# Basis blocks loaded and rounded over 112, 80 or 128 rows instead of 128

**Profiler page.** The page is one execution under the profiler, slowest core; times in us unless marked ns, Lnnn a source line. Parts: engine busy times, 40 slices in busy tenths (PEclk is TensorE's granted clock), DMA queues, the critical chain, the costliest instruction groups (busy, mean ns, idle before and its releaser), DMA issues. The chain is left out here.

```text
span 1149.1 us, 25891 instructions; the slowest of 8 cores (1128.1 to 1149.1 us)
## 1 busy us (share of the span) xinstructions
PE 968.4 (84%) x7464; PEld 865.1 (75%) x7464; DVE 652.2 (57%) x864; ACT 599.4 (52%) x912; POOL 428.8 (37%) x884
## 2 busy tenths in 40 slices
PE   4587599999288899999999687999999996787776
PEld 4586599998287899999999687999999996222222
DVE  3376576776033677777777243768777874222222
ACT  3265466665132566666666232667666663433333
POOL 0000000000255577776776255657767764000000
PEclk9798799999589899999999798999999998889999
DMA  9996299999877699999999775899999995999998
GB/s 232 255 267 168 86 342 342 341 331 337 244 229 212 164 261 262 273 240 267 269 262 263 220 234 155 226 259 273 266 262 269 272 264 156 304 325 304 315 305 246
DMA packets 130967, 295.88 MB, mean 257 GB/s; under 512 B 24324, under 2 KB 49503, under 8 KB 130816
## 3 DMA queue, kind: packets, MB, share of 16 engines
q1 hardware_dynamic: 123664, 269.26, 82.8%
q10 hardware_dynamic: 7168, 24.97, 7.3%
HBM read 201.17 MB, written 93.00 MB: 256 GB/s over the span
## 5 line engine op out<-in xcount | busy, mean ns | idle before, releaser
L554 PE MATMUL psC<-y_high,mat_high 128*128 128x256 f32 x1152 | 338.5, 294 | 21.8 <-POOL d_top L698 11.0
L554 PE MATMUL psC<-y_low,mat_high 128*128 128x256 f32 x1152 | 322.4, 280 | 0.0
L554 PE MATMUL psC<-y_high,mat_low 128*128 128x256 f32 x1152 | 322.0, 279 | 0.0
L638 DVE TENSOR_TENSOR y_low<-d,y_high 128x1024 fp32r<-128x1024 f32 x192 | 237.3, 1237 | 76.0 <-ACT y_high L598 66.3
L554 PEld LDWEIGHTS psC<-y_high,mat_high 128*128 128x128 f32 x1152 | 219.0, 190 | 25.7 <-issue 25.6
L554 PEld LDWEIGHTS psC<-y_high,mat_low 128*128 128x128 f32 x1152 | 219.9, 191 | 0.0
L554 PEld LDWEIGHTS psC<-y_low,mat_high 128*128 128x128 f32 x1152 | 218.2, 189 | 0.0
L598 ACT CAST y_high<-d 128x1024 fp32r<-128x1024 f32 x192 | 200.6, 1045 | 1.4 <-DMA d<-y_d 0.3
L756 PE MATMUL psD<-g,w_out 96*96 96x512 f32 x268 | 131.1, 639 | 46.8 <-ACT g L737 42.4
L612 ACT ACTIVATE shared<-psC 128x272 f32<-128x272 f32 x192 | 76.6, 399 | 179.7 <-DMA g_d<-shared 136.6
L540 PE MATMUL psC<-feat_high,y_low 128*128 128x192 f32 x432 | 108.3, 293 | 47.7 <-POOL y_low L682 47.5
(11 more groups left out here) (90 smaller groups left out, 1633.7 us busy)
## 6 DMA issues: line engine op xcount, KB each, us to landing
d<-y_d SPq DMA_DIRECT2D x384, 271.8 KB, 5.2
y_d<-y SPq DMA_DIRECT2D x64, 544.0 KB, 5.4
shared<-in_basis SPq DMA_DIRECT2D x108, 256.0 KB, 3.9
g<-g_d SPq DMA_DIRECT2D x33, 768.0 KB, 19.5
g_d<-shared SPq DMA_DIRECT2D x192, 104.0 KB
y_d<-y SPq DMA_DIRECT2D x64, 272.0 KB, 5.1
xp<-in_x_patches SPq DMA_DIRECT2D x17, 768.0 KB, 14.5
xr<-in_x_tiles SPq DMA_DIRECT2D x33, 384.0 KB, 16.6
```

The lines of the kernel that those rows point to most:

```text
L554: pe.matmul(out[:, j * NT:(j + NJ - 1) * NT], mat[mk][:, t // 2 % 2, start:start + 128], parts[yk][:, q % 2 * (NJ - 1) * NT:(q % 2 + 1) * ...
L638: v.tensor_tensor(split(y_low, t % L_RING), own_patches(t), split(y_high, t % H_RING).bitcast(F32), ALU.subtract).then_inc(low_set, 1)
```

**Starting point.**

| | us |
|---|---|
| median of 3 runs | 1146.43 |
| lowest, highest | 1144.82, 1148.71 |
| profiled execution: its own time | 1150.68 |
| its span, slowest core (core 7) | 1149.1 |
| spans of all cores | 1128.1 to 1149.1 |
| busy in the span: TensorE matmul, VectorE, ScalarE, GpSimd | 968.4, 652.2, 599.4, 428.8 |
| DMA moved | 295.88 MB, mean 257 GB/s |

**Computes.**

```python
x0 = x                                   # (4, 96, 256, 256), float32
x = gn(x)                                # group norm, 32 groups
x = einsum('oc,bchw->bohw', w_in, x)     # 96 -> 384 channels
xp = 8x8 patches of x
xf = rfft2(xp) * fft_filt
x = irfft2(xf, s=(8, 8)), patches put back
x12 = dwconv(x, w_dw)                    # depthwise 3x3
x1, x2 = x12[:, :192], x12[:, 192:]
x1_3 = relu(dwconv(x1, w_dw3))           # depthwise 3x3
x2_5 = relu(dwconv(x2, w_dw5))           # depthwise 5x5
x = gelu(x1_3) * x2_5
return x0 + einsum('oc,bchw->bohw', w_out, x)
```

**Patch.** The features of a group are packed: for each run of features the rounded parts and then the remainders, with no gap. The 28 blocks of rows 0 to 111 of a tile use features 0 to 48 only (98 rows, loaded as 112); the second group has 72 rows (loaded as 80). `rows(n)` gives how many rows of a block are loaded and rounded: 112 for 28 of the 54, 80 for 14, 128 for 12. Slots of the rounded ring are zeroed by GpSimd ahead of each stretch: all six before the first, partitions 96 to 127 before the second. Matmuls stay as they were, over 128 rows. Features and bases are packed alike, on the host.

```diff
-GROUP_P, GROUP_Q = range(0, 63), range(63, KFEAT)
+GROUPS_P, GROUPS_Q = ((0, 49), (49, 63)), ((63, 91), (91, KFEAT))
...
+        def rows(n):
+
+            k = n % BLOCKS
+            if k < SINGLE:
+                return 112 if k * PIECE < NROW else 80 if k * PIECE < NROW + NSIDE else 128
+            return 80 if (k - SINGLE) % 2 else 128
...
                 wait(sp, basis_cast, n - B_RING + 1)
-                sp.dma_start(basis[:, n % B_RING], io["basis"][n % BLOCKS]).then_inc(basis_in[n % B_RING], 16)
+                sp.dma_start(basis[0:rows(n), n % B_RING], io["basis"][n % BLOCKS][0:rows(n)]).then_inc(basis_in[n % B_RING], 16)
...
                     wait(pool, prod[1], t)
+                    for k in range(1 if t else C_RING):
+                        pool.memset(cast[96:128].bitcast(F32) if t else cast[:, k].bitcast(F32), 0.0).then_inc(emptied, 1)
+                    pool.wait_ge(emptied, C_RING + t // CHUNK)
                     for n in range(t // CHUNK * BLOCKS, (t // CHUNK + 1) * BLOCKS):
                         pool.wait_ge(basis_in[n % B_RING], 16 * (n // B_RING + 1))
 
                         wait(pool, made_ps, user(n - C_RING) + 1)
-                        pool.tensor_copy(cast[:, n % C_RING], basis[:, n % B_RING]).then_inc(basis_cast, 1)
+                        pool.tensor_copy(cast[0:rows(n), n % C_RING], basis[0:rows(n), n % B_RING]).then_inc(basis_cast, 1)
...
-    for h, group in enumerate((GROUP_P, GROUP_Q)):
-        out[..., h, 0:len(group)] = high[..., group.start:group.stop]
-        out[..., h, 64:64 + len(group)] = (a - high)[..., group.start:group.stop]
+    for h, groups in enumerate((GROUPS_P, GROUPS_Q)):
+        at = 0
+        for first, last in groups:
+            size = last - first
+            out[..., h, at:at + size] = high[..., first:last]
+            out[..., h, at + size:at + 2 * size] = (a - high)[..., first:last]
+            at += 2 * size
```

More of the change, by code:

```diff
@@ L423, in stage_conv @@
         cast = y_low[:].rearrange("p n s (h c f) -> p (n s h) c f", c=PIECE, f=128)
-        basis_cast = sem("basis_cast")
+        basis_cast, emptied = sem("basis_cast"), sem("emptied")
         clear = sem("clear_c")
@@ L885, in feature_rows @@
     out = np.zeros(a.shape[:-1] + (2, 128), np.float32)
-    for h, group in enumerate((GROUP_P, GROUP_Q)):
-        for at in (0, 64):
-            out[..., h, at:at + len(group)] = a[..., group.start:group.stop]
+    for h, groups in enumerate((GROUPS_P, GROUPS_Q)):
+        rows = [k for first, last in groups for k in 2 * list(range(first, last))]
+        out[..., h, 0:len(rows)] = a[..., rows]
     return out
```

**Outcome.** Run time went down by 0.84%.

The changed kernel took 1137.6 us (median of 4 runs, 1134.94 to 1140.01) against 1146.44 us before: a ratio of 0.9916 (95% interval 0.9888 to 0.9943), 8.8 us less by the medians.

A forecast was written before the change was run, and what follows sets the result against it. The prediction took two stretches of loading, rounding and multiplying 54 basis blocks, mostly bound by loading, to hold up the whole kernel. It summed 2 x 4 = 8 us of gain, memsets hidden, to 1138.5 us, range 1132 to 1145.

The forecast's parts named there:

- Loading bounds most of the stretches: Two stretches, one ahead of each half of the 192 channel steps: basis loads set the pace, 1.1 us a block.
- a floor of 0.9 us a block: Both stretches: TensorE's eight matmuls a block, 0.11 us each, allow no block faster than 0.9 us.
- Some 4 us a stretch: Both stretches: gain taken as about two thirds of the some 6 us a stretch that bytes alone would give.
- A 112-row block would by bytes alone come every 0.96 us: Both stretches: time in proportion to bytes, 80-row blocks at the 0.9 us floor; some 6 us a stretch.
- Part of a load's latency is fixed: Basis loads in both stretches: part of the 3.9 us landing does not shrink with bytes, so less is gained.
- The first 18 us of the second stretch gain nothing: Start of the second stretch: TensorE works off a backlog, first at a granted clock of 0.59, so no gain.
- The memsets cost 2.7 us each and hide: Ahead of each stretch: 2.7 us each time, hidden under the 11.42 us wait for block 4 and 15.83 us wait.
- The way to the other side: Both stretches: smaller loads land no sooner, first memset delays TensorE 2.7 us; 1149 us; slower by over 0.3%: 0.05.

**Why the prediction was right, and where a term of it was not.**

The main cause of the measured 8.8 us: the basis loads carry 16% fewer bytes and so land sooner, which shortens the round trip that paces the two stretches in which the matrices are made. With the loads alone put back to 128 rows, and narrower casts, packing and memsets kept, the ratio to the kernel before was 1.0003 (0.9979 to 1.0027) instead of 0.9916.

- *Loading bounds most of the stretches, above a floor of 0.9 us a block set by the matmuls.* Right. With the kernel before, full loads and one more basis slot, the stretches were 6.1 and 6.4 us shorter and the ratio 0.9891 (0.9847 to 0.9934); on the slowest core TensorE did 80 to 88 matmuls in 10 us of the second stretch, where it had done 69 to 74.
- *Some 4 us a stretch, two thirds of what bytes alone would give.* The sum was right: 3.8 and 4.3 us (82.1 to 78.3 us, 77.0 to 72.7 us), 1137.6 us against the forecast 1138.5 us. It was so partly by luck, as two terms in it were off in opposite ways.
- *A 112-row block would by bytes alone come every 0.96 us instead of 1.1 us, an 80-row one at the floor of 0.9 us.* Two thirds of these steps are 2.6 us a stretch from the 28 blocks of 112 rows and 1.9 us from the 14 blocks of 80 rows. In the first stretch the 24 blocks of 112 rows behind the first four took 1.12 us each before (26.9 / 24) and 1.07 us after, a third of the step to 0.96 us and 1.2 us in all. The eight 80-row blocks in a row went from 1.12 to 0.89 us (8.9 to 7.1 us over eight), all the way to the floor, and in the second stretch from 1.15 to 0.95 us; the two parts with 80-row blocks gave 1.8 and 1.6 us in the first stretch. With only the 80-row blocks cut the stretches lost 2.7 and 2.9 us, with only the 112-row blocks 0.7 and 0.4 us, against full loads; in the time of the whole kernel it was 0.56% and 0.31%.
- *Part of a load's latency is fixed.* The landings bear this out: 3.9 us for 256 KB before, 3.6 us for 224 KB and 2.8 us for 160 KB in the changed kernel. From 1.1 us for 96 KB, an estimate of the part that does not shrink is 1.0 us. A slot's round trip is landing plus cast, and four share it. This gives estimates of (3.9 + 0.61) / 4 = 1.13 us a block before, (3.6 + 0.61) / 4 = 1.05 us for 112 rows and (2.8 + 0.61) / 4 = 0.85 us for 80 rows, less than the floor; for five slots and full loads (4.3 + 0.61) / 5 = 0.98 us, where 1.00 us was measured. The Trainium skill, DMA: Bandwidth & Descriptors, section "Anatomy of one DMA — SWDGE (gpsimd) path", puts a DMA's time at about 2.0 us fixed plus its bytes over 436 GB/s, for another issue path than this kernel's. An estimate by it would be 2.6 us for 256 KB and 2.4 us for 160 KB. The shortest landing in the trace of before, 2.7 us, is close to the first; the medians, 3.9 and 2.8 us, fell by 1.1 us and not by 0.2 us. Here the measurement decides. A landing also depends on the loads beside it: 160 KB took 2.6 us among its like and 3.1 us where every other load had 256 KB.
- *Why the 112-row blocks gave less than their bytes* is explained only in part. A fixed latency does not do it, as it takes the same share off both cuts. In the first stretch, between blocks 4 and 28, GpSimd waited 8.9 us for loads before and 8.1 us after, and beside that 2.8 and 2.6 us for TensorE (means of the cores), which smaller loads do not shorten. The rest is not shown, and may be the spread of single executions.
- *The first 18 us of the second stretch gain nothing, as TensorE works off a backlog.* Nearly: blocks 0 to 16 went from 17.9 to 17.2 us. But the sum took 4 us for this stretch too, with nothing off for its start, and it gave 4.3 us. In the changed kernel the granted clock was 0.70 in the first 10 us of that stretch (partly 1.2, partly 2.4 GHz), behind some 10 us without tile or basis matmuls, and then 1.00.
- *The memsets cost 2.7 us each and hide.* Right: 2.83 and 2.65 us. The first cast starts 2.9 us later, the fifth only 0.2 us later (19.9 against 19.7 us behind the stage's start), as it waits for a load either way. With the memsets done twice over the ratio was 0.9930 (0.9907 to 0.9954) instead of 0.9916, and the stretches 77.9 and 73.6 us instead of 78.3 and 72.7 us.
- *The way to the other side, landing times that are nearly all fixed,* did not come about: 160 KB landed in 2.8 us where 256 KB had taken 3.9 us.

What stays open: the profiled execution was 15.7 us shorter than that of before. On its slowest core 4.2 and 5.8 us of that are the two stretches; the rest, among it an earlier start of the third stage and 3.7 us in the tile steps between the stretches, has no counterpart in the change and is not explained by a run.

**What to carry to other kernels.**

Where loads go through a ring of slots and the DMA engines are not full, count the round trip: landing plus the consumer's work, over the number of slots, beside the floor of the engine that uses the data. Fewer bytes shorten only a part of the landing: 28 of 54 loads cut by an eighth were worth 0.4 to 1.6 us a stretch, 14 cut by three eighths 2.7 to 4.1 us, each less alone than on top of the other. One more slot was worth over 6 us with no byte saved, though landing grew by 0.4 us with it. Do not read the gain off an engine's total wait for loads: it fell from 74.7 to 55.1 us on one core even with the full loads put back, as new work had moved into the idle time. Preparation such as a memset is free if it sits ahead of a wait for a load that is longer than itself, which the idle column of the timeline tells.

**What the runs showed of the hardware.**

A load's landing depends on the loads around it: 160 KB landed in 2.6 us among its like and in 3.1 us where every other load had 256 KB; 256 KB landed in 3.7 to 3.9 us among its like with four slots, and in 4.3 us with five. GpSimd's cast of 512 elements a row took 0.61 us over 80, 112 and 128 rows alike.
